# The last chunk's second layer norm in two halves, in a fused FFN, attention and FFN block on eight cores

## The edit

In the last chunk (`end`, chunk 3), stats, mean, root and rows of tiles 0 and 1 are events of their own, called b0, within the moe and down events of tiles 1 to 3 of that chunk; the turn of these two tiles stands between `down0` and `down` of the last tile. Tiles 2 and 3 keep the places that all four had, as b1. The order of all other events is as it was. For (b, 3) the table LN now has two numbers where it had one, and the helper `ln_of` finds the one that a turn waits for. The slices of mv, sd and rs that root and rows work on are those of the two tiles. The wait in front of rows on earlier turns is now for min(2 * ln, 14).

```diff
--- before.py
+++ after.py
@@ -175,12 +175,22 @@
             add(("moe", v))
             if j:
                 add(("norm", v - 1))
+                if last:
+                    add(("stats", "b", c, j - 1))
+                if last and j == 2:
+                    add(("mean", "b0", c))
             if c >= 2:
                 feed(early, 1, "max0")
             add(("down0", v))
+            if last and j == 2:
+                add(("root", "b0", c))
+            if last and j == 3:
+                add(("turn", "b", c, 0))
             if not last and j in (1, 2):
                 add(("turn", "a", c + 1, j - 1))
             add(("down", v))
+            if last and j == 2:
+                add(("rows", "b0", c))
             add(("root2", v))
             if c >= 2:
                 feed(early, 1, "max0")
@@ -216,15 +226,15 @@
     end = NC - 1
     values(end - 1, (0, 1))
     add(("norm", NT - 1))
-    statistics("b", end)
+    add(("stats", "b", end, TC - 1))
+    add(("mean", "b1", end))
     values(end - 1, (2, 3))
-    add(("root", "b", end))
+    add(("root", "b1", end))
     add(("preexp",))
     add(("zero",))
     feed(early, len(early), "max0")
     score(2)
-    add(("rows", "b", end))
-    add(("turn", "b", end, 0))
+    add(("rows", "b1", end))
     score(1)
     add(("turn", "b", end, 1))
     score(3)
@@ -470,6 +480,13 @@
                 return x_own[:, HOME[c, j]]
             return x[:, c % 2, j]
 
+        def ln_tiles(part, c):
+
+            return range(OT * int(part[1]), OT * int(part[1]) + OT) if part in ("b0", "b1") else range(tiles_of(c))
+
+        def ln_of(part, c, h):
+            return LN[(f"{part}{h}", c) if (part, c) == ("b", NC - 1) else (part, c)]
+
         def chunk_of(v):
             return (v // TC, v % TC) if v < NT else (NC + v - NT, 0)
 
@@ -685,9 +702,10 @@
                     act.wait_ge(y_done, TC * c)
                 nc.scalar.activation(hidden(c)[:, u % IC], relu[:, u % 2], ACT.Square).then_inc(hid_done, 1)
 
-            def root(ln, n):
-                act.wait_ge(mv_ready, ln + 1)
-                nc.scalar.activation(sd[:, 0:n], mv[:, 0:n, 1], ACT.Sqrt, bias=eps_t[:, 0:1]).then_inc(sd_ready, 1)
+            def root(part, c):
+                act.wait_ge(mv_ready, LN[(part, c)] + 1)
+                n = slice(ln_tiles(part, c)[0], ln_tiles(part, c)[-1] + 1)
+                nc.scalar.activation(sd[:, n], mv[:, n, 1], ACT.Sqrt, bias=eps_t[:, 0:1]).then_inc(sd_ready, 1)
 
             def turned_hi(event):
                 c, h = event[2:]
@@ -716,7 +734,7 @@
                     act.wait_ge(mv_ready, LN[("a", NC + 1)] + 1)
                     nc.scalar.activation(sd_own[:], mv[:, 0:1, 1], ACT.Sqrt, bias=eps_t[:, 0:1]).then_inc(sd_own_ready, 1)
                 elif kind == "root" and what != ["a", NC]:
-                    root(LN[tuple(what)], tiles_of(what[1]) if what[0] == "a" else TC)
+                    root(*what)
                 elif kind == "turn":
                     turned_hi(event)
                 elif kind == "up":
@@ -838,13 +856,12 @@
 
             def ln_mean(part, c):
                 v_.wait_ge(stats_done, stats_count[0])
-                for j in range(tiles_of(c)):
+                for j in ln_tiles(part, c):
                     last = nc.vector.bn_aggr(mv[:, j], stat[:, j])
                 last.then_inc(mv_ready, 1)
 
             def ln_rows(part, c):
                 ln = LN[(part, c)]
-                n = tiles_of(c)
                 if c >= NC:
                     t = c - NC
                     if t:
@@ -856,11 +873,12 @@
                     nc.vector.tensor_scalar(xn[:, OT + t], x_own[:, t], mv[:, 0, 0:1], rs_own[:, t:t + 1], ALU.subtract, ALU.mult).then_inc(xn_ready, 1)
                     return
                 v_.wait_ge(sd_ready, ln + 1)
-                link(nc.vector.reciprocal(rs[:, 0:n], sd[:, 0:n]))
+                n = slice(ln_tiles(part, c)[0], ln_tiles(part, c)[-1] + 1)
+                link(nc.vector.reciprocal(rs[:, n], sd[:, n]))
                 if ln:
 
-                    v_.wait_ge(turned, 2 * ln)
-                for j in range(n):
+                    v_.wait_ge(turned, min(2 * ln, 4 * NC - 2))
+                for j in ln_tiles(part, c):
                     last = nc.vector.tensor_scalar(xn[:, j], x_tile(c, j), mv[:, j, 0:1], rs[:, j:j + 1], ALU.subtract, ALU.mult)
                 last.then_inc(xn_ready, 1)
 
@@ -1014,7 +1032,7 @@
             def turn(event):
 
                 part, c, h = event[1:]
-                pe.wait_ge(xn_ready, LN[(part, c)] + 1)
+                pe.wait_ge(xn_ready, ln_of(part, c, h) + 1)
                 bank = bank_of(event)
                 bank_free(event)
                 for j in range(min(OT, tiles_of(c))):
```

## The program it belongs to

```python
x = x + 0.5 * ffn(layernorm(x))
x = x + attn(layernorm(x))       # causal, 16 heads of 16
x = x + 0.5 * ffn(layernorm(x))

def ffn(h):
    scale = top_k(h @ gate_w, 2).sum(-1)
    y = square(relu(h @ up_w)) @ down_w + (h @ expert_weight) * scale
    return layernorm(y) * ln_gamma + ln_beta     # the reference's rsqrt form
```

## Baseline

| | |
|---|---|
| median of 3 runs | 291.4 us (291.16 to 291.69) |
| the profiled execution's own time | 292.02 us |
| its span, slowest core (core 2) | 290.0 us; the 8 cores 285.5 to 290.0 us |
| TensorE (PE) busy | 262.7 us, 91% of the span |
| VectorE (DVE) busy | 170.7 us, 59% |
| ScalarE (ACT) busy | 135.9 us, 47% |
| GpSimd (POOL) busy | 35.5 us, 12% |
| chain that ended last | PE 74%, DVE 18%, DMA 3%, ACT 2%, issue 2% |

### One profiled run, no edit

How to read it: one execution, slowest core, us unless ns; L and a number is a source line. 1 busy time by engine, 2 the same in 40 slices (tenths; PEclk the granted TensorE clock), 3 DMA queues, 4 the chain that set the end, 5 groups by cost and what they waited for, 6 DMA issues and landing times.

```text
span 290.0 us, 5784 instructions; the slowest of 8 cores (285.5 to 290.0 us)
## 1 busy us (share of the span) xinstructions
PE 262.7 (91%) x2260; PEld 197.2 (68%) x2260; DVE 170.7 (59%) x450; ACT 135.9 (47%) x289; POOL 35.5 (12%) x81
## 2 busy tenths in 40 slices
PE   7299999999999999999899959988879989999793
PEld 7178898789986788866688846744435545556582
DVE  4516666547577588876567872399997740000323
ACT  2438324962326742246531254632426468777431
POOL 4003000025000070001152110300010120000000
PEclk9869999999999999999999998999999999999999
DMA  6982000399912038400058604484000000000001
GB/s 98 295 217 81 1 0 0 106 191 215 172 18 70 5 108 142 75 2 1 1 159 143 109 0 111 111 138 83 2 0 2 3 2 2 2 2 2 0 3 36
DMA packets 14155, 19.65 MB, mean 68 GB/s; under 512 B 2928, under 2 KB 12912, under 8 KB 13744
## 3 DMA queue, kind: packets, MB, share of 16 engines
q1 hardware_dynamic: 14128, 19.28, 30.9%
HBM read 13.38 MB, written 3.80 MB: 59 GB/s over the span
## 4 chain that ended last, share of the span: by engine, by line
PE 74%; DVE 18%; DMA 3%; ACT 2%; issue 2%; SPq 1%; DVEq 0%; ACTq 0%
PE ps L1031 29%; PE ps L1092 22%; PE ps L1206 8%; DVE mxp L973 6%; PE ps L1191 5%; DVE ps L877 4%; DMA raw_u<-in_up_w 3%; PE ps L1023 2%; PE ps L1187 2%; PE ps L1150 2%; DVE xn L864 1%; PE ps L1162 1%; DVE Q L985 1%; PE ps L1227 1%; DVE xT L872 1%
## 5 line engine op out<-in xcount | busy, mean ns | idle before, releaser
L796 ACT ACTIVATE pr<-ps 128x512 f32<-128x512 f32 (+3 forms) x96 | 46.9, 494 | 35.7 <-PE ps L1191 33.6
L1092 PE MATMUL ps<-wd,hT 128*128 128x256 f32 x256 | 59.1, 380 | 0.0
L1031 PE MATMUL ps<-xT,wall 128*128 128x512 f32 x192 | 52.9, 427 | 5.3 <-DVE xT L872 4.7
L1092 PEld LDWEIGHTS ps<-wd,hT 128*128 128x128 f32 x256 | 47.5, 190 | 5.9
L1031 PEld LDWEIGHTS ps<-xT,wall 128*128 128x128 f32 x192 | 37.8, 199 | 13.9 <-issue 4.9
L877 DVE CUSTOM_DVE_ANT_0 ps<-ps,mask 128x512 f32<-128x512 f32 (+1 forms) x48 | 41.3, 880 | 2.1 <-PE ps L1162 2.0
L1206 PE MATMUL ps<-pr,V 128*17 128x128 f32 (+6 forms) x768 | 34.8, 256 | 1.2 <-ACT sums L803 1.1
L1191 PE MATMUL ps<-Q,K 128*128 128x128 bf16 (+6 forms) x384 | 33.5, 209 | 1.1 <-DVE Q L985 1.1
L1191 PEld LDWEIGHTS ps<-Q,K 128*128 128x128 bf16 x384 | 22.2, 100 | 9.6 <-issue 2.3
L730 ACT ACTIVATE relu<-ps 128x512 f32<-128x512 f32 x32 | 19.1, 598 | 18.2 <-PE ps L1031 18.1
L758 ACT ACTIVATE sd<-mv,eps_t 128x1 f32<-128x1 f32 x18 | 5.3, 295 | 43.2 <-DVE mv L930 43.2
(11 more groups left out here) (101 smaller groups left out, 324.8 us busy)
## 6 DMA issues: line engine op xcount, KB each, us to landing
k_parts_d<-parts SPq DMA_DIRECT2D x8, 384.0 KB, 3.8
K<-k_parts_d SPq DMA_DIRECT2D x4, 768.0 KB, 9.1
K<-ones SPq DMA_DIRECT2D x4, 512.0 KB, 6.6
K<-k_parts_d SPq DMA_DIRECT2D x4, 512.0 KB, 11.3
raw_u<-in_up_w SPq DMA_DIRECT2D x2, 512.0 KB, 8.4
wd<-in_down_w SPq DMA_DIRECT2D x1, 1024.0 KB, 10.1
x<-in_x SPq DMA_DIRECT2D x2, 512.0 KB, 7.7
K<-k_parts_d SPq DMA_DIRECT2D x4, 256.0 KB, 12.6
```

The source lines that it names most:

```text
L796: nc.scalar.activation(pr[:, e % NPR, :, q0:P], ps[:, bank_of(event), :].rearrange("p (j q) -> p j q", j=G)[:, :, q0:P], ACT.Exp, scale=SC ...
L1031: mm = nc.tensor.matmul(dst, lhs(a, k), rhs(b, k), start=(n == 0), stop=(n == 3 * len(chunks) - 1))
L1092: mm = nc.tensor.matmul(ps[:, bank_of(ring), 0:D], hid[:, i, P * j:P * j + P], wd[:, i, :], start=(i == 0), stop=(i == IC - 1))
```

## Timing with the edit

New time over old: 1.0077, so slower.

| | before | after |
|---|---|---|
| median of 4 | 291.28 us (291.16 to 291.69) | 294.36 us (293.88 to 294.57, and one of 323.70) |
| ratio to before | | 1.0077, 95% interval 1.0045 to 1.0109 |
| the profiled execution's own time | 292.02 us | 294.14 us |
| its span, slowest core | 290.0 us (core 2) | 292.1 us (core 7) |
| spans of the 8 cores | 285.5 to 290.0 us | 284.8 to 292.1 us |

The kernel after is 0.8% slower. The execution of 323.70 us, disturbed on one die (granted clock 0.80 to 0.82), is in the median and not in the ratio. The two medians alone stand 1.1% apart.

The account below looks back on a forecast made before the run. It took VectorE to bound the kernel from the last down product to the first turn; 0.3 us from rows ending earlier plus 0.7 us from the moved turn made 1.0 us, giving 290.4 us, range 289.3 to 291.4.

Parts of the forecast that it names:

- the first turn, 0.66 us: Moved from behind the rows into the last down products, where VectorE is later anyway: 0.7 us off.
- The delay of the last sum by VectorE's own work: Behind tile 14's sum: 1.95 us of moved work against 0.64 us idle, so the last sum starts about 1.4 us later.
- The shorter tail: After the last sum: 1.9 us of statistics, means and rows taken out; last rows end 0.3 us earlier.
- this fall: From 174 to 176 us: TensorE at 0.50 of its clock; less waiting may shorten this, in the range only.
- The other side: Before the last sum: VectorE holds TensorE's banks, delay 2.9 us instead of 1.4, ending at 291.9 us; slower 0.09.

## Looking back

### Why the prediction was wrong

**What happened.** The kernel went from 291.28 to 294.36 us (ratio 1.0077, 1.0045 to 1.0109). Forecast were 290.4 us, in a range of 289.3 to 291.4. The main cause is a wait for a PSUM bank: the first turn (TensorE's transposes of the first two tiles), now in the middle of the last tile's down products, writes bank 0, and TensorE had to wait 2.64 us there (the stand, below) until VectorE had copied the turned maxima out of that bank, though the rows to turn were ready at 160.22 us and TensorE at 161.04. With nothing changed but the bank of this turn (1 for 0, with the zeroing of bank 1 put behind it) the kernel took 290.01 us, ratio 0.9919 to the kernel before (0.9895 to 0.9942). With the wait alone put into a kernel that had the first turn back in its old place, the time rose from 289.35 us (ratio 0.9887) to 293.45 us (1.0043).

**The step that failed: "the first turn, 0.66 us, no longer stands behind the rows but in the last down products, where VectorE is later anyway".** The prediction took 0.7 us off for it. It looked at what the turn reads, and at who is later, but not at what the turn overwrites. VectorE being late is just what makes it bad: the copy out of bank 0 stands in VectorE's order behind the rows of tiles 0 and 1, two maxima, tile 14's norm and a statistic. So TensorE stood 2.64 us with half of its down products still to do, and with the clock held that alone put the last sum, tile 15's, 2.0 us later (13.0 against 11.1 us after tile 13's sum). On the seven cores whose clock fell it came 14.1 to 14.7 us after that of tile 13, against 9.8 before; the prediction had 11.2 in effect (9.8 and 1.4). With bank 1 it was 11.1.

The 0.7 us weren't to be had in this way even with a free bank. In the kernel with the first turn in its old place, where it reads only the rows of tiles 0 and 1, it ran while VectorE still made the last rows. It was the split of the rows that took it from behind them. Against that, its move with bank 1 gave 0.3 us in the tail and cost 0.6 us ahead of the last sum.

**The delay of the last sum by VectorE's own work, 1.4 us: right.** Its terms (1.95 less 0.64 us) add up to 1.3, and with bank 1, where only that was left, the last sum came 1.3 us later than before. Without the turn there, and so without VectorE's copy of its low part, it was 0.7 us.

**The shorter tail: right up to the rows, its size too small behind them.** From the last sum to the end of the last rows the prediction reckoned 1.7 us less (1.4 us lost ahead of the sum, 0.3 won behind it); it was 6.1 us for 7.8, 1.6 less. From there to the first key product it took off 0.7 us, the turn; it was 2.6 us for 4.4 to 4.6, 1.8 to 2.0 less. That second part was mis-sized, and what the sum left out there is the clock. Before, TensorE's granted clock fell to half in the tail on every core; on core 7, from 170 to 174 us:

```profile
170.00:174.00 4.00, 2.85 (x22) 2.59 (x26) 1.78 (x5) 2.39 (x5) 0.00 (x0) 0.64 0.00 0
```

After, it stayed at 1.00 from 170 to 178 us on all eight cores. The prediction saw this fall and kept it out of its sum: with bank 1 the first key product came 2.2 us earlier (19.8 us after tile 13's sum, 22.0 before), and without the turn in the down products 2.5 us (19.5), where 1.0 was forecast. That the clock is the difference is read from the rows: with the first turn back in its old place the stretch from the last rows to the first key product, with one turn less in it than before, took 2.9 us at full clock, against 4.4 to 4.6 at a mean of 0.6. One turn is about 0.7 of these 1.4 to 1.7 us. No run held the clock of the kernel before by itself.

**The clock, given back and taken again.** The stand moved the fall instead of doing away with it. On seven of eight cores the clock fell around its end, between 0.5 us before and 1.2 us after it, and was at half in the last down products (1.2 for 2.4 GHz; 0.65 of full clock from 162 to 166 us on core 7, four down steps in 2.92 us for 1.89). On the eighth, with a stand of the same 2.64 us, it held, and the last sum came at 13.0 us for 14.1 to 14.7: the stand is 2 us of the loss, the clock 1 to 1.7 us. When the stand was filled with 14 useless transposes the clock held on all cores, and the kernel took 291.53 us, ratio 0.9975 (0.9950 to 1.0000). The Trainium skill, "TensorE: Matmul & The Clock Gate", section "What's actually happening", says that "the default state is throttled, and activity releases the throttle", and that the hardware's look at activity runs free of the kernel.
**The rest, in the masked maxima.** On four of eight cores of the kernel after the clock fell once more, at 212.7 to 215.9 us, where TensorE and VectorE take turns at two pairs of banks, and the masked maxima took 28.4 to 29.7 us for 27.2. The slowest core was one of them; this is 2.5 us of its span, made up in part by its early arrival at tile 13. The time is that of the slowest core of eight, so one such core is enough. With the wait alone it was four of eight, with bank 1 one of eight, without the turn there and with the stand filled none, before none. That the stand makes this second fall more frequent is what these counts suggest, from one profile of each kernel; it isn't shown, and one core had the second fall without the first. The granted clock of the single cores tells more. In the kernel after and the one with the wait alone, seven cores fell between 0.5 us before and 0.1 us after the end of the stand, and each of them fell again 51.2 us later. Five fell 0.6 to 1.4 us after the end, and none of them fell again. All nine second falls, those without a first one too, began 9.3 to 9.6 us after the first masked maximum did. So whether a core falls a second time goes with where its first fall lands in the work. Why the two keep this distance isn't shown.

**The other side, named but too small.** The prediction's way to a slower kernel was "VectorE holds TensorE's banks and delays the last sum by 2.9 us instead of 1.4", with 291.9 us and a chance of 0.09. It was a bank that VectorE held, but with 4.3 to 4.9 us of delay on seven cores and 3.3 on the eighth, and not 2.9. A look at the bank table and at VectorE's order around the copy would have turned this from an aside into the main case.

### What to carry to other kernels

Before a piece of TensorE's work is moved ahead, ask what it overwrites as well as what it reads: find the last user of its bank, and where that user's reader stands in its engine's order. A bank that was long free at the old place can be the newest one at the new place; here another bank, free since long before, turned +0.8% into -0.8%. Ask, too, whether the piece has to move: once the rows were split, it fitted into an idle stretch of TensorE at its old place, and that kernel was at least as fast (-1.1%). And a stand in a full-clock stretch may cost twice, once for itself (2.0 us here) and once for the slower products behind it (1.0 to 1.7 us).

### What the runs showed of the hardware

- A stand of TensorE (a wait in which it runs nothing) of 2.5 to 2.6 us can be enough for the clock to fall from 2.4 to 1.2 GHz, and needn't be: all eight cores fell in the tail of the kernel before (2.6 us), seven of eight in the down products of the kernel after (2.64 us), five of eight with the wait alone (2.55 us). A fall cost 0.5 to 1.7 us in the down products.
- In the two kernels with a stand in the down products, a second fall came 51.2 us after the first on seven cores, and on none of the five whose first fall came 0.6 us or more after the end of the stand.
- Useless transposes in a stand (14 in 1.69 us) held the clock on all eight cores, and the kernel with more work was the faster one: 0.9975 against 1.0077 of the kernel before.
- In a stretch bound by VectorE, where TensorE was busy for 2.85 of 4 us, the granted clock fell on some cores and held on others in the same kernel (core 7 of the kernel after had 0.80 from 212 us and 0.50 from 216 us, core 2 had 1.00). It made the masked maxima 1.2 to 2.5 us longer, although VectorE bounds that stretch: at the lower clock VectorE came to wait for the products, 0.42 and 1.10 us on core 7 ahead of two of them, where TensorE had waited for VectorE.
